# The last mixture of eight experts: turned second products, gates on inner values, routing beside the first products

## The edit

The two functions of the expert loop and the routing become one stage, which also stores the output. Groups are now outside and experts inside; all matrices are loaded once, into buffers for all eight experts, issued beside the layernorm. The second product has a 128x128 block of W2 as weights and moves 400 tokens' hidden values; the results of all eight experts, and b2 times the gates, add up in one PSUM tile, which ScalarE copies, TensorE transposes back and VectorE adds to x. The gates are split in two fp32r parts, transposed, and broadcast over the partitions with one fp32r matmul for each expert and group (`pick`); VectorE multiplies the hidden values by them (`scale`). The first products of the first group stand between the routing's steps, and those of expert and group n + 8 ahead of the second product of n. The running counts come from one scan in place of 32 additions. Each group's output is stored as soon as it is added.

```diff
--- before
+++ after
-def all_experts(nc, k, experts, E, func, gates, acc):
...
-            def down(e, j, g, prev=0):
-                s = TG * e + g - prev
-                pe.wait_ge(h_ready, FC * s + 2 * FC)
-                pe.wait_ge(y_added, s + 1)
-                gg = (g - prev) % TG
-                for jb in range(BG):
-                    for ci in range(FC):
-                        last = pe.matmul(py[0:SQ, gg % 2, jb * D:(jb + 1) * D], hidden[:, gg % 2, ci, jb * SQ:(jb + 1) * SQ],
-                                         w2[:, j, ci, :], start=(ci == 0), stop=(ci == FC - 1))
-                last.then_inc(y_full, 1)
...
-def l3_ffn(nc, k, ins):
-
-
-    with Scope(nc, "f3") as o:
...
+def l3_ffn(nc, k, ins, out):
...
+        def loads(sp):
+            sp.dma_start(wg[:, :], ins["L3_Wg"]).then_inc(r_in, 16)
+            for part in range(2):
+                sp.dma_start(b2[part * E3:(part + 1) * E3, :], ins["L3_b2"]).then_inc(r_in, 16)
+            for e in range(E3):
+                sp.dma_start(w1[:, e, :], ins["L3_W1"][e]).then_inc(w_in[e], 16)
+                sp.dma_start(b1[:, e, :], ins["L3_b1"][e]).then_inc(w_in[e], 16)
+                sp.dma_start(w2[:, e, :, :], ins["L3_W2"][e].rearrange("(c p) d -> p c d", p=128)).then_inc(w_in[e], 16)
+
+        layernorm(nc, k, "ln3f", loads=loads)
...
+        weights = c.sb("weights", [SQ, B, 2, E3])
+        picker = c.sb("picker", [2 * E3, E3, 128], F32R)
+        own = c.sb("own", [2 * E3, NT], F32R)
+        hidden = c.sb("hidden", [128, 2, E3, FC, NTG])
+        yT = c.sb("yT", [128, 2, NTG])
+        ph = c.ps("ph", [128, 3, 512])
+        pw = c.ps("pw", [128, 2, 512])
+        py = c.ps("py", [128, 2, 512])
+        pt = c.ps("pt", [128, 512])
...
+            for g in range(TG):
+                s = slice(g * BG, (g + 1) * BG)
+                sp.wait_ge(added, g + 1)
+                sp.dma_start(out[s].rearrange("b q d -> q b d"), k.x[:, s, :]).then_inc(stored, 16)
+            sp.wait_ge(stored, 16 * TG)
...
+            def up(n):
+                g, e = divmod(n, E3)
+                if g == 0:
+                    pe.wait_ge(w_in[e], 48)
+                for ci in range(FC):
+                    m = n * FC + ci
+                    if m >= 3:
+                        pe.wait_ge(gelued, m - 2)
+                    pe.matmul(ph[:, m % 3, 0:NTG], w1[:, e, ci * 128:(ci + 1) * 128], k.xnT[:, g * NTG:(g + 1) * NTG],
+                              start=True, stop=True).then_inc(up_full, 1)
+
+            def turn(g):
+                for j in range(BG):
+                    b = g * BG + j
+                    last = pe.transpose(turn_ps[g][0:2 * E3, j * SQ:(j + 1) * SQ],
+                                        weights[:, b, :, :].rearrange("q n e -> q (n e)"), k.ident[0:SQ, 0:SQ])
+                last.then_inc(turned, 1)
+
+            def pick(n):
+                g, e = divmod(n, E3)
+                if n == 0:
+                    pe.wait_ge(own_ready, TG)
+                    pe.wait_ge(picker_made, 1)
+                if n >= 2:
+                    pe.wait_ge(scaled, n - 1)
+                pe.matmul(pw[:, n % 2, 0:NTG], picker[:, e, :], own[:, g * NTG:(g + 1) * NTG],
+                          start=True, stop=True).then_inc(w_full, 1)
+
+            def down(n):
+                g, e = divmod(n, E3)
+                if e == 0 and g >= 2:
+                    pe.wait_ge(y_kept, g - 1)
+                pe.wait_ge(scaled, n + 1)
+                for ci in range(FC):
+                    pe.matmul(py[:, g % 2, 0:NTG], w2[:, e, ci, :], hidden[:, g % 2, e, ci, :],
+                              start=(e == 0 and ci == 0), stop=False)
+
+            def back(g):
+                pe.wait_ge(y_kept, g + 1)
+                if g:
+                    pe.wait_ge(added, g)
+                for j in range(BG):
+                    last = pe.transpose(pt[0:SQ, j * D:(j + 1) * D], yT[:, g % 2, j * SQ:(j + 1) * SQ], k.ident[:, :])
+                last.then_inc(back_full, 1)
+
+            pe.wait_ge(r_in, 48)
+            for b in range(B):
+                last = pe.matmul(pt[0:SQ, b * E3:(b + 1) * E3], k.xnT[:, b * SQ:(b + 1) * SQ], wg[:, :], start=True, stop=True)
+            last.then_inc(routed, 1)
+            for e in range(E3):
+                up(e)
+                if e == COUNT:
+                    pe.wait_ge(ones_ready, 1)
+                    pe.matmul(pw[0:SQ, 1, 0:2 * B * E3], k.ones[0:SQ, 0:SQ], one[:, :, :, :], start=True, stop=True).then_inc(counted, 1)
+                    pe.matmul(pw[0:SQ, 0, 0:2 * B * E3], k.lower[0:SQ, 0:SQ], one[:, :, :, :], start=True, stop=True).then_inc(counted, 1)
+                if e == TURN:
+                    pe.wait_ge(weighted, 1)
+                    for g in range(TG):
+                        turn(g)
+            pick(0)
+            pick(1)
+            for n in range(STEPS):
+                g, e = divmod(n, E3)
+                if n + E3 < STEPS:
+                    up(n + E3)
+                if n + 2 < STEPS:
+                    pick(n + 2)
+                down(n)
+                if e == 1 and g:
+                    back(g - 1)
+                if e == E3 - 1:
+                    pe.matmul(py[:, g % 2, 0:NTG], b2[:, :], own[:, g * NTG:(g + 1) * NTG].bitcast(F32),
+                              start=False, stop=True).then_inc(y_full, 1)
+            back(TG - 1)
...
+            def keep_outputs(g):
+                act.wait_ge(y_full, g + 1)
+                act.copy(yT[:, g % 2, :], py[:, g % 2, 0:NTG]).then_inc(y_kept, 1)
+
+            act.preload_act_table(ACT.Exp)
+            act.wait_ge(exp_ready, 1)
+            act.activation(e_[:, :, :], e_[:, :, :], ACT.Exp).then_inc(exped, 1)
+            act.preload_act_table(ACT.Gelu)
+            for e in range(E3):
+                gelu(e)
+                if e == TURN:
+                    for g in range(TG):
+                        act.wait_ge(turned, g + 1)
+                        act.copy(own[:, g * NTG:(g + 1) * NTG], turn_ps[g][0:2 * E3, 0:NTG]).then_inc(own_ready, 1)
+            for n in range(STEPS):
+                g, e = divmod(n, E3)
+                if n + E3 < STEPS:
+                    gelu(n + E3)
+                if e == 0 and g:
+                    keep_outputs(g - 1)
+            keep_outputs(TG - 1)
...
+            dve.tensor_tensor(picker[:, :, :], k.ident[0:2 * E3, 0:E3].unsqueeze(2).to_broadcast([2 * E3, E3, 128]),
+                              k.ident[0:2 * E3, E3:2 * E3].unsqueeze(2).to_broadcast([2 * E3, E3, 128]), ALU.add).then_inc(picker_made, 1)
+            ch.done(dve.memset(runs[:, :, :], 1.0))
+            ch.done(dve.memset(runs[:, :, 0], 0.0))
+            dve.wait_ge(routed, 1)
...
+            dve.sem_inc(ones_ready, 1)
+            ch.done(dve.tensor_tensor(prod[:, :, :, :], nbe(one), probs[:, :, :].unsqueeze(1).to_broadcast([SQ, 2, B, E3]), ALU.mult))
+            ch.done(dve.tensor_reduce(pair[:, :, :], prod[:, :, :, :], X, ALU.add))
+            ch.done(dve.tensor_tensor(den[:, :], pair[:, 0, :], pair[:, 1, :], ALU.add))
+            ch.done(dve.tensor_scalar(den[:, :], den[:, :], 1e-9, None, ALU.add))
+            ch.done(dve.reciprocal(inv[:, :], den[:, :]))
+            ch.done(dve.tensor_tensor(pair[:, :, :], pair[:, :, :], inv[:, :].unsqueeze(1).to_broadcast([SQ, 2, B]), ALU.mult))
+            dve.wait_ge(counted, 1)
+            ch.done(dve.tensor_copy(flat(count), pw[0:SQ, 1, 0:2 * B * E3]))
+            ch.done(dve.tensor_tensor_scan(flat(run), runs[:, :, :].rearrange("q e b -> q (e b)"), flat(count), 0.0, ALU.mult, ALU.add))
+            ch.done(dve.tensor_tensor(flat(run), flat(run), flat(count), ALU.subtract))
+            dve.wait_ge(counted, 2)
+            ch.done(dve.tensor_tensor(flat(pos), flat(run), pw[0:SQ, 0, 0:2 * B * E3], ALU.add))
+            ch.done(dve.scalar_tensor_tensor(flat(pos), flat(pos), float(CAP), flat(one), ALU.is_lt, ALU.mult))
+            ch.done(dve.tensor_tensor(nbe(pos), nbe(pos), pair[:, :, :].unsqueeze(3).to_broadcast([SQ, 2, B, E3]), ALU.mult))
+            ebn = lambda n: pos[:, :, n, :].rearrange("q e b -> q b e")
+            ch.done(dve.tensor_tensor(gates[:, :, :], ebn(0), ebn(1), ALU.add))
+            ch.done(dve.tensor_copy(weights[:, :, 0, :].bitcast(F32R), gates[:, :, :]))
+            dve.tensor_tensor(weights[:, :, 1, :].bitcast(F32R), gates[:, :, :], weights[:, :, 0, :], ALU.subtract).then_inc(weighted, 1)
+
+            def scale(n):
+                g, e = divmod(n, E3)
+                dve.wait_ge(w_full, n + 1)
+                dve.wait_ge(gelued, (n + 1) * FC)
+                dve.tensor_tensor(hidden[:, g % 2, e, :, :], hidden[:, g % 2, e, :, :],
+                                  pw[:, n % 2, 0:NTG].unsqueeze(1).to_broadcast([128, FC, NTG]), ALU.mult).then_inc(scaled, 1)
+
+            def add(g):
+                s = slice(g * BG, (g + 1) * BG)
+                dve.wait_ge(back_full, g + 1)
```

(157 more changed lines are left out.)

## The program it belongs to

```python
logits = xt @ Wg                       # xt: 1600 x 128, layernorm of x; Wg: 128 x 8
gates = softmax(logits)
idx1 = argmax(gates); mask1 = one_hot(idx1); gate1 = sum(gates * mask1)
idx2 = argmax(where(mask1 > 0, -inf, logits)); mask2 = one_hot(idx2); gate2 = sum(gates * mask2)
w1, w2 = gate1 / (gate1 + gate2 + 1e-09), gate2 / (gate1 + gate2 + 1e-09)
pos1 = position of the token among those of expert idx1; pos2 = the same, after all first choices
keep1, keep2 = pos1 < C, pos2 < C      # C = 2 * 2 * 1600 / 8
h = gelu(xe @ W1[e] + b1[e])           # W1: 8 x 128 x 512
ye = h @ W2[e] + b2[e]                 # W2: 8 x 512 x 128
x = x + ye[idx1, pos1] * (w1 * keep1) + ye[idx2, pos2] * (w2 * keep2)
```

## Baseline

| | us |
|---|---|
| median of 3 runs | 2539.92 |
| lowest and highest | 2537.13, 2540.59 |
| the profiled execution's own time | 2547.37 |
| its span in the profile | 2545.6 |
| PE (TensorE) busy | 2148.0 (84%) |
| ACT (ScalarE) busy | 1454.1 (57%) |
| DVE (VectorE) busy | 1288.3 (51%) |
| last feed-forward part, from its layernorm (2282.2) to the end | 263.4 |

### One profiled run, no edit

The page is one execution under the profiler, slowest core; times in us unless marked ns, Lnnn a source line. Parts: engine busy times, 40 slices in busy tenths (PEclk is TensorE's granted clock), DMA queues, the critical chain, the costliest instruction groups (busy, mean ns, idle before and its releaser), DMA issues. The chain is left out here.

```text
span 2545.6 us, 45852 instructions
## 1 busy us (share of the span) xinstructions
PE 2148.0 (84%) x18128; PEld 1496.1 (59%) x18128; DVE 1288.3 (51%) x1666; ACT 1454.1 (57%) x1758; POOL 237.9 (9%) x305
## 2 busy tenths in 40 slices
PE   4767978979789469999748999979966999976998
PEld 2544855747558246666435666647744666655886
DVE  4552342334333566666557777743236666643111
ACT  2334445454454458888637888852235888872332
POOL 1005023140230400000010000010010000000000
PEclk9997989989889789999869999978987999996999
DMA  5758336354463568888046788620034887720000
GB/s 182 230 171 294 149 136 238 113 197 181 148 219 113 162 142 186 187 187 186 17 111 153 186 187 187 158 61 1 0 79 109 184 188 187 186 65 1 26 17 21
DMA packets 119703, 352.73 MB, mean 139 GB/s; under 512 B 20122, under 2 KB 54800, under 8 KB 118896
## 3 DMA queue, kind: packets, MB, share of 16 engines
q1 hardware_dynamic: 105728, 322.40, 46.6%
q0 software_dynamic: 13776, 27.54, 3.7%
HBM read 257.58 MB, written 91.23 MB: 137 GB/s over the span
## 5 line engine op out<-in xcount | busy, mean ns | idle before, releaser
L947 ACT ACTIVATE a_probs<-a_score 128x1200 f32<-128x1200 f32 x768 | 858.0, 1169 | 202.5 <-PE a_score L860 202.3
L860 PE MATMUL a_score<-a_qstack,a_kstack 128*128 128x400 f32 x2304 | 552.0, 371 | 56.9 <-DVE a_qstack L1030 56.0
L860 PEld LDWEIGHTS a_score<-a_qstack,a_kstack 128*128 128x128 f32 x2304 | 379.3, 190 | 227.3 <-issue 178.9
L822 PE MATMUL a_numer<-a_probs,a_v 128*18 128x200 f32 (+1 forms) x9216 | 470.2, 334 | 0.0
L822 PEld LDWEIGHTS a_numer<-a_probs,a_v 128*18 128x18 f32 (+1 forms) x9216 | 228.1, 97 | 183.7 <-issue 87.7
L1021 DVE TENSOR_TENSOR a_kstack<-a_kraw,a_kstack 64x2888 fp32r<-64x2888 f32 x90 | 284.8, 3165 | 2.8
L1030 DVE TENSOR_TENSOR a_qstack<-a_qrep,k_groupmask 128x1600 fp32r<-128x1600 f32 x48 | 87.6, 1826 | 172.3 <-PE a_score L860 143.1
L1016 DVE CAST a_kstack<-a_kraw 128x2888 fp32r<-128x2888 f32 x90 | 149.9, 1665 | 10.7 <-DVE a_own L1081 9.3
L1487 ACT ACTIVATE f3d_hidden<-f3d_ph,f_b 128x400 f32<-128x400 f32 x128 | 76.1, 594 | 117.3 <-PE f3d_ph L1445 110.0
L1697 PEld LDWEIGHTS f0r_ph<-f0r_xsT,f0r_w 128*128 128x128 f32 x896 | 118.8, 198 | 30.5 <-issue 12.5
L1697 PE MATMUL f0r_ph<-f0r_xsT,f0r_w 128*128 128x128 f32 x896 | 122.6, 281 | 9.3 <-DVE f0r_xsT L1878 9.3
(11 more groups left out here) (360 smaller groups left out, 2782.8 us busy)
## 6 DMA issues: line engine op xcount, KB each, us to landing
a_kraw<-keys SPq DMA_DIRECT2D x384, 361.0 KB, 6.2
values<-kv_vst SPq DMA_DIRECT2D x32, 1296.0 KB
a_v<-values SPq DMA_DIRECT2D x48, 864.0 KB, 5.8
keys<-kv_made SPq DMA_DIRECT2D x48, 722.0 KB
l0a_ctxT<-in_ctxT SPq DMA_DIRECT2D x16, 722.0 KB, 6.4
kv_ctxT<-in_ctxT SPq DMA_DIRECT2D x16, 722.0 KB, 6.6
l0a_ctx<-in_ctx SPq DMA_DIRECT2D x16, 704.0 KB
l0a_mask<-in_mask_BxSxS_ik SPq DMA_DIRECT2D x16, 564.1 KB
```

Source lines behind the costliest of these rows:

```text
L822: last = pe.matmul(numer[32 * g:32 * g + PC, p * 2 * SQ:(p + 1) * 2 * SQ], v[0:rows(t), j, t, (2 * g + p) * PC:(2 * g + p + 1) * PC], prob ...
L860: last = pe.matmul(to, kstack[:, j, g * SK + t * 128:g * SK + (t + 1) * 128], qstack[:, j, g * GH:(g + 1) * GH, :], start=True, stop=not s ...
L947: act.activation(probs[:, n % NP, :].rearrange("p (g q) -> p g q", g=SPAN), slot_ps[:, n % 2, :, 0:GQ], ACT.Exp, scale=HSCALE).then_inc(ex ...
```

## On the chip

Run time went down by 1.6%.

The changed kernel takes 2498.52 us (median of 4 runs, 2496.55 to 2499.02) against 2538.53 us before in the same comparison: a ratio of 0.984, interval 0.9823 to 0.9857. The profiled execution took 2499.02 us, with a span of 2497.3 us.

A forecast was written before the change was run, and what follows sets the result against it. The prediction took TensorE to bound the kernel where the change acts. Its terms, -26 - 34.5 + 7 + 8 - 4 = -49.5 us, with 1.5 us given back for issuing transfers, made 2492 us, range 2483 to 2506.

The forecast's parts named there:

- TensorE bounds the part: In the expert loop TensorE is busy for 192.93 of 193.80 us at full clock; ScalarE and VectorE wait for it.
- The opening, 33 us less: Before the loop, first matrices start behind the logits' matmuls, at about 2300.8 instead of 2335.3: 34.5 us less, 1.5 given back.
- 27 transfers issued beside the layernorm cost 1.5 us: Inside the layernorm, issuing 27 transfers gives back 1.5 us of the saving.
- The second product turned round, 26 us less: In the expert loop, the second product takes the first's shape: 32 x (3.5 - 2.7) = 26 us less.
- Each gate broadcast costs at most 0.23 us of TensorE, 7 us in all: Added on TensorE: 32 gate broadcasts, at most 0.23 us each by six score matmuls in 1.36 us, so 7 us.
- Counts, transposes and the bias, 8 us: Added on TensorE: counts, transposes of gates and outputs and the bias, an estimate of 8 us.
- The end, 4 us less: At the end, a quarter of the output is left to store instead of all: about 4 us gained.
- The cold start stays: At the first products, the slow start remains: 16 instructions took 8.37 us, 8 warm ones 2.85.
- The way to slower: TensorE at lower clock for a good third of the new stage, ending near 2554 us; chance of slower 0.03.

## Afterwards

### Why the prediction was right, and which step missed

The forecast was 2492 us (range 2483 to 2506) and the kernel took 2498.5. The main cause of the gain was named: the opening of the part, where the routing stood alone in front of the products. From the layernorm's start to the first product it took 53.1 us and takes 20.5, which is 32.6 of the 38.5 us that the part gained in the traces. One term was mis-sized, the gate broadcasts: a small fp32r matmul for each expert and group that copies a token's gate to all partitions cost 0.58 us and not 0.23. The range still held, since this term was off by only 11 us.

- **TensorE bounds the part.** Right: in the new loop TensorE's busy column covers all of 171 us at full clock (it counts the short gaps at the broadcasts as busy), and VectorE's scaling (58.1 us in 32 pieces) and the GELUs hide behind it.
- **The opening, 33 us less.** Right, by 32.6 us in the trace: from the layernorm's start to the first product 53.1 us before, 20.5 after. With the order alone changed, so that the routing ran to its end ahead of the first products, the kernel took 2514.05 us, 15.5 more, of which 12.8 lay in the changed part of the trace. So 13 to 15 us of this gain are overlap, and the rest comes from what left the path. By the rows of before, the product with b2, its addition and the barrier behind it took 10.7 us (2324.65 to 2335.30), and 32 small additions took 6.4 us where one scan takes 0.69 now. No run takes these two apart.
- **27 transfers issued beside the layernorm cost 1.5 us.** Right in kind, a little low: the first logits matmul came 15.2 us behind the layernorm's start in place of 13.1, 2.0 later. In four variants of the changed kernel, which issue the same transfers, it was 0.7 to 2.7 later.
- **The second product turned round, 26 us less.** Right: with it turned back (in a kernel that leaves out the sum over the experts, though not its matmuls) the time was 2523.09 us, 24.6 more, and a step took 6.72 us in place of 5.94. In a step the turned product moves 8 x 400 = 3200 columns in 2.68 us where the old one moved 32 x 128 = 4096 in 3.50, so the gain is nearly all in the columns: each cost 0.84 to 0.85 ns in both.
- **Each gate broadcast costs at most 0.23 us of TensorE, 7 us in all.** Here the forecast missed. The 30 in the loop cost 0.58 us each, and the two that stand side by side ahead of it 0.56 us together: 18.0 us, or 11 more than forecast. This eats all that the stretch from the first product to the last addition should have gained: 11 us less were foreseen, and it went from 202.0 to 200.8 us. The figure of 0.23 came from score matmuls that stand six in a row, all of 128 rows. The broadcast has 16 rows between products of 128: its weight load waited 0.57 us, and the load behind it 0.19 us. With zeros filling the operands up to 128 rows, and the order, the type and TensorE's waits as they were, the step fell from 5.94 to 5.55 us and the kernel to 2489.38 us. With two 16-row broadcasts side by side the pair cost one such wait and two steps took 11.50 us in place of 11.88. With two products of 2.68 us in a step, a broadcast with 128 rows costs 5.55 - 5.36 = 0.19 us, so the forecast's "at most 0.23" held for a matmul of 128 rows; what failed was to carry it over to one of 16. The Trainium skill, "TensorEngine Tiling (Array Packing)", section Key Properties, says that changing the tiling mode drains TensorE. The traces agree with such a drain, since the 16-row load starts 2.77 us behind the start of a product that takes 2.68, so only when it has ended, and the way to 16 rows and back costs 0.39 us more than 128 rows would; but they show the rows of an instruction and not its mode, so that this is a change of mode is not shown.
- **Counts, transposes and the bias, 8 us.** About right: b2's product added up to 0.97 us to a step (6.91 in place of 5.94) and stands three times in the loop, the transposes back 0.45 three times, the counts took 0.9 and the gates' transposes 1.4, and the tail behind the last second product is 1.7 us longer. That is about 8 us together.
- **The end, 4 us less.** Right: 8.3 us behind the last addition became 3.6, since a quarter of the output is left to store.
- **The cold start stays.** Nearly: before, the first 16 matmuls took 8.37 us where 16 take 5.54 at full clock, 2.8 more; in the changed kernel the first 24 took 9.81 where 24 take 8.22, 1.6 more. The logits matmuls now run right ahead of them. This gave back 1.2 us that the forecast did not have.
- **The way to slower did not occur.** The lower of the two clocks, 1.2 GHz (0.50), was already granted when the layernorm began. TensorE was busy for only 3.0 of the 15.2 us up to the logits, and the lower clock lasted until about 2295.6, some 3 us into the first products; the loop ran at 1.00.

### What to carry to other kernels

Price a small matmul from a row that has its neighbours too, not only its length: the busy column hides gaps, the distance between the starts of the same product in two steps shows them. If a matmul of few rows has to stand between matmuls of 128, fill its operands with zero rows or put several together; here the filling was worth 9 us, and standing two together about 5. A serial routing chain can be hidden behind work that does not need its result; that was worth 13 to 15 us here. Where a product can be turned, count the columns that move in either form: weights of 128 columns with 3200 moving in place of weights of 100 with 4096 were worth 25.

### What the hardware showed beyond expectation

A matmul of 16 rows between fp32 matmuls of 128 rows cost 0.39 us more than one of 128 rows that does the same, twice what the matmul itself costs (0.19 us). The type plays no part in the wait: b2's fp32 product with 16 rows shows the same 0.57 us ahead of its weight load, and again behind it, while the filled fp32r broadcast shows none.

```profile
2366.67 0.29 PEld L1950 LDWEIGHTS f_py<-f_own,f_b 16*128 16x128 f32 x2 [0.57 <-issue]
...
2367.53 2.31 PEld L1887 LDWEIGHTS f_ph<-k_xnT,f_w 128*128 128x128 f32 x8 [0.57 <-issue]
```

No run varied the number of rows otherwise, but the trace of the changed kernel holds two more cases. The counting matmuls have 100 rows and stand between the same products of 128; the first weight load starts 0.34 us ahead of its matmul, while the product before it still streams, and the four matmuls take 0.86 us, which is what 4 x 256 columns take at 0.84 ns. So 100 rows cost nothing extra. In an earlier layer, matmuls of 2 rows stand between ones of 128, and there the load starts together with its matmul, not ahead of it; the two and the two 128-row ones before them take 0.69 us (1736.54 to 1737.23), where four of their neighbours, 40 of which take 4.45 us, would take 0.44.

```profile
2302.23 0.17 PEld L1932 LDWEIGHTS f_pw<-f_one,k_ones 100*100 100x100 f32 x1
2302.57 0.60 PE L1932 MATMUL f_pw<-f_one,k_ones 100*100 100x256 f32 x2
```

```profile
1736.54 0.38 PE L1388 MATMUL f_py<-f_b,f_own 128*100 128x128 f32 x2
1736.85 0.25 PEld L1389 LDWEIGHTS f_py<-f_sb,k_ones 2*100 2x100 f32 x2
1736.85 0.46 PE L1389 MATMUL f_py<-f_sb,k_ones 2*100 2x128 f32 x2
```
